# Leaf stage of an attention and soft-tree kernel: fp32 transposes, halves from PSUM, doubled buffers, reordered lists

## The edit

The normalised rows are transposed as they are, in fp32 (8 transposes for a pair in place of 16), and so are the leaf probabilities (4 in place of 8). ScalarE takes the high half from PSUM and VectorE the low half as the difference from PSUM; GpSimd keeps only the four small operations of the statistics. The output bias is added once to both halves of the leaf values in place of every row (the leaf probabilities of a row sum to one). The transposed rows, the transposed leaves (SBUF and PSUM), the last level's output and the statistics each get two buffers; the transposed rows keep one pair of PSUM banks. Each engine's list for a turn is put in a new order, statistics run three pairs ahead instead of two, and the result of a pair comes two turns after its logits instead of three.

```diff
 def b_x_T(p):                                          # TensorE
-    wait(pe, b_xnl, 2 * p + 2)
-    wait(pe, b_xT_ready, p)
+    wait(pe, b_xn, 2 * p + 2)
+    wait(pe, b_xTl, p)
     for t in range(2):
-        for a in range(2):
-            for k in range(KC):
-                at = (a * KC + k) * P
-                mm = nc.tensor.transpose(bank[:, t, :].bitcast(F16)[:, at:at + P],
-                                         xnh[:, t, a, k * P:(k + 1) * P], ident16[:])
+        for k in range(KC):
+            mm = nc.tensor.transpose(bank[:, t, k * P:(k + 1) * P], xn[:, t, k * P:(k + 1) * P], ident[:])
...
-def b_leaf_T(p):
+def b_leaf_T(p, par):
-    wait(pe, lpl_done, p + 1)
-    wait(pe, lT_ready, p)
+    wait(pe, lvl_done, DEPTH * (p + 1))
+    wait(pe, lTl, p - 1)
     for t in range(2):
-        for a in range(2):
-            for c in range(LC):
-                at = ((t * 2 + a) * LC + c) * P
-                mm = nc.tensor.transpose(tr_bank[:, at:at + P], lph[:, t, a, c * P:(c + 1) * P], ident16[:])
+        for c in range(LC):
+            at = (t * LC + c) * P
+            mm = nc.tensor.transpose(bank[:, 6 + par, at:at + P], lpf[:, par, t, c * P:(c + 1) * P], ident[:])
...
 def body_b(j, par, q):                                 # TensorE
-        b_leaf_T(j - 2)
         b_logits(j, par)
+        b_leaf_T(j - 1, 1 - par)
         b_x_T(j + 1)
-        b_mix(j - 2)
+        b_mix(j - 2, par)
...
+def b_x_low(p, par):                                   # VectorE
+    wait(dve, b_xTh, p + 1)
+    nc.vector.tensor_tensor(xT_b[par][:, :, 1, :], bank[:, 0:2, :], xT_b[par][:, :, 0, :], ALU.subtract).then_inc(b_xTl, 1)
+
-def b_leaf_low(p, statistics_of):
+def b_leaf_low(p, par, statistics_of=None):
-    nc.vector.tensor_tensor(lph[:, :, 1, :], lp[1], lph[:, :, 0, :], ALU.subtract).then_inc(lpl_done, 1)
+    nc.vector.tensor_tensor(lT_v[:, :, 1, :], bank[:, 6 + par, :].rearrange("p (t n) -> p t n", t=2), lT_v[:, :, 0, :],
+                            ALU.subtract).then_inc(lTl, 1)
...
 def body_b(j, par, q):                                 # VectorE
-        b_statistics(j + 2)
-        b_leaf_low(j - 1, j + 2 if has_b(j, 2) else None)
-        b_aggregate(j + 2)
-        b_result(j - 3, jp, jq)
-        b_leaves(j)
+        b_x_low(j + 1, 1 - par)
+        b_leaves(j, par)
+        b_result(j - 2, par, q - 1)
+        b_statistics(j + 3)
+        b_leaf_low(j - 1, 1 - par, j + 3 if has_b(j, 3) else None)
+        b_aggregate(j + 3)
...
 def body_b(j, par, q):                                 # ScalarE
-        b_leaf_high(j - 1)
-        b_leaf_T_out(j - 2)
         b_branches(j, par)
-        b_x_normalise(j + 2, 0)
-        b_x_T_out(j + 1)
-        b_x_high(j + 2, 0)
-        b_x_normalise(j + 2, 1)
-        b_x_high(j + 2, 1)
+        b_leaf_high(j - 1, 1 - par)
+        b_x_high(j + 1, 1 - par)
+        b_factors(j)
+        b_x_normalise(j + 2, 0, par)
+        b_x_normalise(j + 2, 1, par)
...
 def body_b(j, par, q):                                 # GpSimd
-        b_rstd_of(j + 2)
-        b_x_bias(j + 1, 0)
-        b_x_bias(j + 1, 1)
-        b_x_low(j + 2)
+        b_rstd_of(j + 3, 1 - par)
```

More of the change, by code:

```diff
@@ L119, in build @@
         cxT = v_room[:, 0].rearrange("p a n -> p (a n)")
-        lT = v_room[:, 1].rearrange("p a n -> p (a n)")
-        lph = bv_room[:].bitcast(F16).rearrange("p (t a m) -> p t a m", t=2, a=2)
+        lT_b = [v_room[:, 1 - n].rearrange("p a n -> p (a n)") for n in range(2)]
+        lpf = xnh[:].rearrange("p t a n -> p (t a n)").bitcast(F32).rearrange("p (n t m) -> p n t m", n=2, t=2)
+        rstd_b = bv_room[:, 0:4].rearrange("p (n t) -> p n t", n=2)
+        shift_b = bv_room[:, 4:12].rearrange("p (n k t) -> p n k t", n=2, k=2)
+        xT_b = [room.rearrange("p (t a n) -> p t a n", t=2, a=2) for room in (
+            xT[:].rearrange("p t n -> p (t n)"), qT[:].rearrange("p n a c t -> p (n a c t)"))]
         ob = wk_f[:].rearrange("p (a t) n -> p a t n", a=2)
@@ L171, in build @@
             "rden_done", "cx_done", "cxh_done", "cxl_done", "cxT_mm", "cxT_ready", "wo_mm", "x2_done"))
[L172 to L176, removed]
+        b_stats, b_aggr, b_veps, b_rstd, b_shift, b_xn = (sem(n) for n in (
+            "b_stats", "b_aggr", "b_veps", "b_rstd", "b_shift", "b_xn"))
+        b_xT_mm, b_xTh, b_xTl, lg_mm, th_done, fr_done, lvl_done = (sem(n) for n in (
+            "b_xT_mm", "b_xTh", "b_xTl", "lg_mm", "th_done", "fr_done", "lvl_done"))
+        lT_mm, lTh, lTl, mix_mm, ob_done = (sem(n) for n in ("lT_mm", "lTh", "lTl", "mix_mm", "ob_done"))
         stored = [sem("stored0"), sem("stored1")]
@@ L244, in iterations_b @@
                 body(j, j % 2, j // 2)
-            with eng.Fori(3, NQ - 1) as q:
+            with eng.Fori(3, NQ - 2) as q:
                 for par in range(2):
                     body(2 * q + par, par, q)
-            for j in range(NP - 2, NP + 3):
+            for j in range(NP - 4, NP + 3):
                 body(j, j % 2, j // 2)
@@ L569, in b_logits @@
                     pe.wait_ge(pTl_done, NG * NT)
-                wait(pe, b_xT_ready, p + 1)
+                wait(pe, b_xTl, p + 1)
                 wait(pe, th_done, p - 1)
@@ L574, in b_logits @@
                         for k in range(KC):
-                            at = (a * KC + k) * P
-                            mm = nc.tensor.matmul(bank[:, 2 + par, t * 256:t * 256 + NI], xT[:, t, at:at + P],
+                            mm = nc.tensor.matmul(bank[:, 2 + par, t * 256:t * 256 + NI], xT_b[par][:, t, a, k * P:(k + 1) * P],
                                                   g_s[:, w, k, 0:NI], start=(n == k == 0), stop=(n == 2 and k == KC - 1))
@@ L579, in b_logits, with b_mix @@
                     mm.then_inc(lg_mm, 1)
-            def b_leaf_T(p):
+            def b_leaf_T(p, par):
                 if isinstance(p, int) and p == 0:
                     pe.wait_ge(cxT_ready, NT)
-                wait(pe, lpl_done, p + 1)
-                wait(pe, lT_ready, p)
+                if isinstance(p, int) and p == 1:
+                    pe.wait_ge(scale_set[LV_], 1)
+                wait(pe, lvl_done, DEPTH * (p + 1))
+                wait(pe, lTl, p - 1)
                 for t in range(2):
-                    for a in range(2):
-                        for c in range(LC):
-                            at = ((t * 2 + a) * LC + c) * P
-                            mm = nc.tensor.transpose(tr_bank[:, at:at + P], lph[:, t, a, c * P:(c + 1) * P], ident16[:])
+                    for c in range(LC):
+                        at = (t * LC + c) * P
+                        mm = nc.tensor.transpose(bank[:, 6 + par, at:at + P], lpf[:, par, t, c * P:(c + 1) * P], ident[:])
                 mm.then_inc(lT_mm, 1)
-            def b_mix(p):
+            def b_mix(p, par):
                 at_bank = mix_bank(p)
@@ L596, in b_mix @@
                     pe.wait_ge(lo_set[LV_], LC)
-                wait(pe, lT_ready, p + 1)
+                wait(pe, lTl, p + 1)
+                lT = lT_b[par]
                 for t in range(2):
@@ L610, in body_b @@
                     return
-                if has_b(j, -2):
-                    b_leaf_T(j - 2)
                 if has_b(j, 0):
@@ L617, in body_b @@
                     max_rows(5, LV_, max_room(5))
+                if has_b(j, -1):
+                    b_leaf_T(j - 1, 1 - par)
                 if has_b(j, 1):
@@ L863, in body @@
                         normalise(i + 2)
-                    if g == 3 and isinstance(i, int) and i == NT - 2:
-                        b_normalise(0)
                     if g > 0 and has(i, 0):
@@ L880, in body @@
                                 gates_low(3)
-                    if g == 0 and isinstance(i, int) and i == NT - 1:
-                        b_normalise(1)
-                    if g == 1 and isinstance(i, int) and i in (NT - 2, NT - 1):
+                    if g == 1 and isinstance(i, int) and i in (NT - 2, NT - 1, NT):
                         b_statistics(i - NT + 2)
-                    if g == 2 and isinstance(i, int) and i in (NT - 2, NT - 1):
+                    if g == 2 and isinstance(i, int) and i in (NT - 2, NT - 1, NT):
                         b_aggregate(i - NT + 2)
+                    if g == 3 and isinstance(i, int) and i == NT - 1:
+                        bias_to_leaf_values(0)
+                    if g == 0 and isinstance(i, int) and i == NT:
+                        b_x_low(0, 0)
                 if isinstance(i, int) and i == -2:
@@ L890, in body, with bias_to_leaf_values @@
                     keys_low(1)
+            def bias_to_leaf_values(m):
+                dve.wait_ge(bout_in, 16)
+                dve.wait_ge(lv_mm, m + 1)
+                nc.vector.tensor_tensor(lv_f(m), bank[:, (7, 5)[m], :].rearrange("p (a n) -> p a n", a=2),
+                                        bout_r[:].rearrange("p (a n) -> p a n", a=2), ALU.add).then_inc(lv_copied, 1)
             def leaf_values_max():
```

(133 more changed lines are left out.)

## What the kernel has to compute

```python
x = x + xattn(layernorm(x), ctx)                       # attention stage
q    = layernorm(x) @ Wq.T                             # leaf stage
gate = sigmoid(q @ routers.T)                          # 255 inner nodes of a tree of depth 8
lp = ones(rows, 256)
for level in range(8):                                 # 1, 2, 4, ... 128 nodes
    n = 2 ** level
    g = gate[:, n - 1:2 * n - 1]
    lp = lp * broadcast(stack([1 - g, g]))             # probability of each of 256 leaves
x = x + (lp @ leaf_values) @ Wout.T + Wout_b
```

## Where the time went without the edit

| what | value |
|---|---|
| time, median of 3 runs | 567.38 us (566.78 to 569.23) |
| the profiled execution: its own time, and its span | 567.18 us, 565.2 us |
| busy share of the span: PE, DVE, ACT, POOL | 88%, 85%, 60%, 53% |
| leaf stage, 445 to 535 us: DVE busy in each 15 us | 14.19 to 14.59 us |
| the same stretch: PE, ACT, POOL busy in each 15 us | 10.12 to 12.49, 9.05 to 10.83, 7.94 to 10.45 us |
| the same stretch: granted clock of TensorE, mean of each 15 us | 0.83 to 1.00 |
| chain of waits: starts of the same DVE product (L953) of four successive pairs | 467.53, 477.40, 487.25, 497.17 us |
| chain of waits from 425 us to the end: DVE L953 | 40.9% |
| eight level products of DVE (L948, L953), means of one added, 440 to 540 us | 6.14 us |
| the same eight in the last pair, after 552.7 us | 2.36 us |
| DVE L935 (residual, 512 wide from PSUM), L943 (low half of leaves), two L919 and two L927 (statistics), one pair | 2 x 0.731, 0.693, 2 x 0.682, 2 x 0.162 us |
| ACT, one each: L1105, L1116, L1121, L1126, L1127, L1132 | 0.808, 1.004, 0.680, 0.632, 0.612, 0.579 us |
| PE, issued at full clock: 24 matmuls of L576, 12 of L604 | 2.63, 2.76 us |
| the same, in stretches of lower clock | 4.47, 5.30 us |

### Its profile

One profiled execution on the slowest core, in us unless ns is written; L12 is line 12 of the kernel. 1 busy time (PEld: TensorE's weight loads), 2 busy tenths in 40 slices (PEclk: granted clock), 3 DMA queues, 4 the chain that ended last, 5 costly groups with the idle time before them and its releaser, 6 DMA issues.

```text
span 565.2 us, 15849 instructions
## 1 busy us (share of the span) xinstructions
PE 496.4 (88%) x5426; PEld 372.8 (66%) x5426; DVE 479.0 (85%) x1033; ACT 337.6 (60%) x610; POOL 300.5 (53%) x405
## 2 busy tenths in 40 slices
PE   4669699999999999999999999999968778667796
PEld 4257577877877887777787788786645455544562
DVE  2476798989989889999998998999488999999985
ACT  1235566656656666666665666666666766566662
POOL 5214566455455555555545555555676757566550
PEclk9789699999999999999999999999997898997999
DMA  8904920000000000000000000000000101011013
GB/s 286 347 3 95 415 73 2 0 0 0 0 0 0 0 0 0 2 2 2 0 0 0 0 0 0 0 0 2 2 1 1 75 39 75 37 66 45 37 74 150
DMA packets 16244, 25.90 MB, mean 46 GB/s; under 512 B 6283, under 2 KB 9995, under 8 KB 15320
## 3 DMA queue, kind: packets, MB, share of 16 engines
q1 hardware_dynamic: 15928, 25.53, 12.5%
q10 hardware_dynamic: 288, 0.00, 0.0%
HBM read 16.83 MB, written 8.39 MB: 45 GB/s over the span
## 4 chain that ended last, share of the span: by engine, by line
PE 49%; DVE 30%; issue 11%; ACT 5%; DMA 2%; DVEq 1%; SPq 1%; POOL 1%; ACTq 0%; POOLq 0%
PE bank L430 15%; DVE wv_f L953 11%; PE bank L455 7%; PE bank L394 6%; PE bank L406 5%; PE bank L381 5%; DVE cT L802 4%; DVE df L774 3%; ACT pr L1028 3%; DVE st L919 2%; PE bank L419 2%; DVE wk_f L935 2%; PE bank L604 2%; DMA ident<-in_eye 2%; PE bank L576 2%
## 5 line engine op out<-in xcount | busy, mean ns | idle before, releaser
L1028 ACT ACTIVATE pr<-df,dq 128x308 f32<-128x308 f32 x128 | 70.7, 553 | 74.2 <-DVE df L774 74.1
L430 PE MATMUL bank<-xT,wq_s 128*128 128x128 f16 x1536 | 102.3, 220 | 1.8 <-ACT xT L1022 1.7
L455 PE MATMUL bank<-wo_s,v_room 128*128 128x512 f16 x384 | 93.2, 379 | 1.2 <-ACT v_room L1045 1.1
L430 PEld LDWEIGHTS bank<-xT,wq_s 128*128 128x128 f16 x1536 | 89.3, 98 | 2.4 <-ACT xT L1022 1.3
L953 DVE TENSOR_TENSOR wv_f<-wv_f 128x8 f32<-128x8 f32 (+6 forms) x112 | 81.7, 729 | 3.9
L1214 POOL TENSOR_TENSOR cxh<-cx,cxh 128x256 f16<-128x256 f32 x64 | 43.2, 675 | 65.7 <-ACT cxh L1040 65.6
L381 PE MATMUL bank<-kd,qT 128*128 128x308 f16 x384 | 72.4, 298 | 4.5 <-DVE kd L694 3.9
L1034 ACT ACTIVATE pT<-bank 103x384 f16<-103x384 f32 x128 | 62.8, 491 | 21.6 <-PE bank L394 15.5
L394 PE MATMUL bank<-ident,pr 128*103 128x128 f32 x384 | 65.4, 280 | 10.9 <-ACT pr L1028 10.7
L604 PE MATMUL bank<-lv_s,v_room 128*128 128x512 f16 x192 | 51.3, 424 | 24.9 <-DVE wk_f L935 23.2
L780 DVE TENSOR_TENSOR pT<-bank,pT 103x384 f16<-103x384 f32 x128 | 69.4, 542 | 4.3 <-ACT pT L1034 4.1
(11 more groups left out here) (106 smaller groups left out, 881.7 us busy)
## 6 DMA issues: line engine op xcount, KB each, us to landing
out_x<-wk_f SPq DMA_DIRECT2D x15, 512.0 KB, 2.6
xs<-in_x SPq DMA_DIRECT2D x7, 1024.0 KB, 10.9
wk_f<-in_W_K SPq DMA_DIRECT2D x4, 256.0 KB, 4.7
wq_f<-in_W_Q SPq DMA_DIRECT2D x1, 1024.0 KB, 7.9
wv_f<-in_W_V SPq DMA_DIRECT2D x1, 1024.0 KB, 9.5
xs<-in_x SPq DMA_DIRECT2D x2, 512.0 KB, 10.4
wo_f<-in_W_O SPq DMA_DIRECT2D x1, 1024.0 KB, 12.4
fq_f<-in_Wq SPq DMA_DIRECT2D x1, 1024.0 KB, 12.1
```

Source lines behind the costliest of these rows:

```text
L430: mm = nc.tensor.matmul(qw_bank[:, m * P:(m + 1) * P], wq_s[:, w, k, m * P:(m + 1) * P], xT[:, 0, at:at + P], start=(n == k == 0), stop=(n ...
L455: mm = nc.tensor.matmul(qw_bank, cxT[:, at:at + P], wo_s[:, w, k, :], start=(k == a == w == 0), stop=(k == KC - 1 and w == 1))
L1028: nc.scalar.activation(pr[:, g % 2, 0:GS], df[:, g % 2, :], ACT.Exp, scale=dq[:, DQ_EXP:DQ_EXP + 1]).then_inc(exp_done, 1)
```

## On the chip

New time over old: 0.965, so faster.

The kernel after takes 548.87 us (median of 4 runs, 548.18 to 549.46) where the kernel before, run beside it, takes 568.31 us. The ratio is 0.965, 95% interval 0.960 to 0.970: 19.4 us faster. The profiled execution took 549.46 us with a span of 547.6 us, against 567.18 and 565.2 us before.

A forecast was written before the change was run, and what follows sets the result against it. VectorE, held while GpSimd works on SBUF, was taken to bound the leaf stage. A pair falling from 9.85 to 8.0 us saves 24 us over about 13 pairs, the drain some 2: 567.4 - 26 = 541 us, range 532 to 551.

The forecast's parts named there:

- Products of 2.36 us a pair: VectorE, leaf stage: without large GpSimd operations the eight levels of a pair fall from 6.14 to 2.36 us, about 3.8 us.
- Low half of the transposed rows from PSUM: VectorE, leaf stage: added work on 1,024 elements from PSUM, estimated at 1.3 us from 0.73 us for 512.
- TensorE at 6.7 us a pair at full clock: TensorE, leaf stage: two products and twelve fp32 transposes, 2.63 + 2.76 + 1.3 = 6.7 us a pair.
- The 24 fp16 transposes of before: TensorE, kernel before: 24 transposes at 0.06 us each take 1.5 us, against 1.3 us for twelve in fp32.
- VectorE's work of 7.4 us a pair: VectorE, leaf stage: 2.4 + 1.3 + 0.7 + 1.4 + 1.3 + 0.3 = 7.4 us; small gaps make it 7.7.
- A pair in 8.0 us: Leaf stage: VectorE's 7.7 us with stretches of lower clock gives 8.0 us a pair, 1.85 us less.
- The chain from the low half of the rows through logits, transposes and high half: Leaf stage, back to the low half of the rows: about 6.9 us, so it fits within VectorE's turn.
- The sum: Whole kernel: 24 us over about 13 pairs plus some 2 us from the shorter drain, 567.4 - 26 = 541 us.
- The way to a slower kernel: Leaf stage: TensorE's lower clock holds throughout, its pair takes about 12 us, time near 597 us; chance of slower 0.03.

## Review

### Why the prediction was right on the cause and wrong on the two ends

The main cause of the 19.4 us is that GpSimd's large SBUF operations no longer hold VectorE. The prediction said that VectorE bounds the leaf stage, and that the eight level products of a pair take 6.14 us only because GpSimd runs four operations of 1.2 us on 512 elements beside them, against 2.36 us alone. Two runs bear this out from both sides. The kernel before with those GpSimd jobs taken away (bias left out, low half moved to VectorE), and with its old order and buffers, took 547.4 us: all of the gain. The kernel after with four GpSimd operations a turn put back, whose results nobody uses, took 591.9 us, 43 us more, and its products went from 2.36 to 6.10 us.

The Trainium skill, page "SBUF — State Buffer", section "Who interferes with whom", states that a VectorE instruction with two SBUF inputs contends with a GpSimd instruction that reads SBUF, and that the lock on the ports they share is exclusive. The trace agrees: a product of 16 elements lasts 1.08 us on average beside GpSimd and 0.18 us without it.

Point by point:

- Products of 2.36 us a pair: measured 2.36 us.
- Low half of the transposed rows from PSUM, estimated at 1.3 us: measured 1.20 to 1.23 us.
- TensorE at 6.7 us a pair at full clock, with fp32 transposes at 0.11 us each: measured 2.76 + 2.62 + 0.44 + 0.89 = 6.71 us. The 24 fp16 transposes of before, put at 1.5 us, take 1.33 us at the measured 0.89 us for 16, as much as the twelve in fp32.
- VectorE's work of 7.4 us a pair: the means of its operations in the kernel after add to 7.43 us, but one starts about 0.1 us before the record of the last one ends, so that together they keep VectorE busy for 6.8 us of a pair.
- A pair in 8.0 us, with 0.6 us for gaps and lower clock: too long by half a microsecond. A pair took 7.49 us. The overlap was left out, and the lower clock did not come: the granted clock was 1.00 in each 15 us from 445 us on, where it was 0.83 to 1.00 before.
- The chain from the low half of the rows through logits, transposes and high half, 6.9 us, said to fit within VectorE's turn: it left out the leaf matmuls (2.76 us), which stand in front of the logits in TensorE's list. VectorE alone no longer sets the pace: TensorE waits 0.3 to 1.3 us in each turn for the low half of the leaves, and the chain goes from there through all four items of TensorE and ScalarE back to VectorE's low half of the rows (472.62 to 481.23 us, 8.6 us, more than a turn).
- The sum, "1.85 us less for about 13 pairs, 24 us, and the shorter drain gives some 2 us": this is the step that failed. It had no term for the entry, and there the new order lost 9.8 us; and the drain, the work behind the last products, cost 2.8 us in place of giving 2. Between the first and the last products the gain was 30.2 us and not 24, for the most part 2.41 us a turn over 12 turns. The real sum is -30.2 + 9.8 + 2.8 = -17.6 us of span. The forecast of 541 us was 8 us too low, and its range, 532 to 551 us, held the time near the upper end. It was luck that it came so near: the turn that was taken too long made up for about 6 of the 14.6 us that the two ends had wrong.
- The way to a slower kernel, TensorE's low clock through the whole stage: it did not come.

The loss at the entry is one of order, not of work. TensorE's list has the logits of pair 0 in front of the last attention product, and they waited 3.11 us for a low half that VectorE's list had put behind attention work; behind that wait the granted clock was 0.63 on average for 4.6 us, and 12 matmuls took 2.08 us and not 1.47. Then tanh of pair 0 was done at 413 us, but its factors stood behind the high half of pair 1, and its products behind the low half of pair 1, until 418.3 us. With three items moved, the first products started at 409.2 us, which gives back 9.1 of the 9.8 us, and the time was 542.9 us. With the low half of the leaves also moved ahead of the results in the last turns the stretch behind the last products fell from 15.3 to 12.4 us and the time to 539.8 us.

What the rest of the change (order, double buffers, halves from PSUM) brings beyond freeing VectorE is small in sum: 0.76 us for each steady turn (7.49 against 8.25 us), 9.8 us over 15 turns (123.9 against 114.1), and the two ends give 12.3 us back (spans of 545.1 and 547.6 us). With both ends put in another order it comes to 7.6 us (539.8 against 547.4 us). Which of its parts makes the 0.76 us was not separated. The chain of the run with the old order has the statistics, the normalisation and the high half in series, through single buffers and through VectorE's list, in which that run has the statistics behind the two low halves.

### What to carry to other kernels

Where VectorE is full and its operations on two SBUF inputs are far longer than their width explains, compare them with the same operations in a stretch where GpSimd is idle; the difference is the price of "free" work on GpSimd, here 3.8 us of a 9.85 us turn. When the order of the lists in a steady loop is changed, write down the first and the last turn on their own: each list is worked in order, and what a steady turn hides behind its neighbours can be waited for at both ends, here 12.6 us of 30 us gained.

### What the hardware showed that was not expected

- The holding goes instruction for instruction. With GpSimd working without a pause, each short VectorE product took about one whole GpSimd operation (1.22 to 1.30 us in the kernel before, 1.19 to 1.27 us with GpSimd work put back into the kernel after), so that four GpSimd operations of 1.2 us stretched three or four products of a pair and left the rest alone. In these traces the cost goes by the number of short products that meet GpSimd and not by their width: one of 16 elements and one of 256 took 1.08 and 1.21 us on average.
- An operation with one SBUF input was held too: in the kernel before, a VectorE multiply of four elements by a constant (L948) took 1.20 us in the one turn in which it started behind a large GpSimd operation (526.71 against 526.63 us), and 0.16 us in most of the others. With GpSimd work put back into the kernel after, the same multiply took 1.22 us in such a place (492.52 against 492.44 us).
- Eight transposes of 128 x 128 in fp32 took 0.89 us in the chain of the kernel after, and sixteen in fp16 took the same 0.89 us in the chain of the kernel before without its large GpSimd jobs. So in these two runs one fp32 transpose cost what the two fp16 transposes of a high and a low half cost.
